# A sandwich layer on one core: a new table of slots for three engines, and a reordered tail with the last output computed tile by tile

## The diff under test

The three tables of slots (PE, ACT, DVE) are written anew: the same units in another order, some slots with up to three units and others with none. In the tail, the projection of batch 7 on PE comes ahead of `f1` 4 to 7 of batch 6, and four of the eight parts of `f2` of batch 6 come behind `gate_t` of batch 7 where two did. DVE takes the norms of batch 7 between the `f1` of batch 6. The last `f2` takes one bank for each of its four row tiles, waits for all of `f1` before the first, and is copied, normed, added and stored by single tiles where the kernel before did it by two. POOL does both halves of the first norm's deviation before those of the second.

The diff, cut: of the tables of slots only the new lines are shown.

```
--- before.py
+++ after.py
@@ -101,7 +101,7 @@
...
-        stored = [sem(f"stored{i}") for i in range(XB + 1)]
+        stored = [sem(f"stored{i}") for i in range(XB)]
...
@@ -116,6 +116,7 @@
...
+        f2_tile_ps, y2_tile_here, tile_stored = sem("f2_tile_ps"), sem("y2_tile_here"), sem("tile_stored")
...
@@ -287,6 +288,15 @@
...
+
+            def f2_last(t):
+
+                bank = banks[take(("f2", B - 1, t), y2_tile_here, t + 1)]
+                if t == 0:
+                    e.wait_ge(f1_low, 8 * B)
+                three(bank[:, 0:256], lambda a, f: inter[:, a, f, t * 128:(t + 1) * 128], lambda a, f: wo_r[:, a, f, :],
+                      range(8), True, False)
+                e.matmul(bank[:, 0:256], ones_r[:], br_r[:, BW], start=False, stop=True).then_inc(f2_tile_ps, 1)
...
@@ -311,61 +321,49 @@
...
+                f1(b - 2, 0), slot(0), f1(b - 2, 1)
+                slot(1), o_t(b - 1, 0)
+                slot(2), f1(b - 2, 2), f1(b - 2, 3), o_t(b - 1, 1)
+                slot(3)
+                slot(4)
                 slot(5), project(b - 1, 0)
                 slot(6), project(b - 1, 1)
...
+                slot(7), project(b - 1, 2), x_t(b + 1, 0), project(b - 1, 3)
+                slot(8), x_t(b + 1, 1)
+                slot(9), f1(b - 2, 4)
                 slot(10), f1(b - 2, 5)
...
+                slot(11)
+                slot(12), f1(b - 2, 6), q_k(b + 1, 0), f1(b - 2, 7)
+                slot(13), q_k(b + 1, 2)
+                slot(14)
+                slot(15), q_k(b + 1, 1), q_k(b + 1, 3)
+                slot(16), y_t(b - 1, 0)
                 slot(17), f2(b - 2, 0, 0)
...
+                slot(18), f2(b - 2, 0, 1)
+                slot(19)
+                slot(20), y_t(b - 1, 1), f2(b - 2, 1, 0)
+                slot(21), f2(b - 2, 1, 1)
+                slot(22), gate(b - 1)
+                slot(23), f2(b - 2, 2, 0)
+                slot(24), gate_t(b - 1), f2(b - 2, 2, 1)
                 slot(25), f2(b - 2, 3, 0)
...
+                slot(26)
+                slot(27), value(b + 1, 0), f2(b - 2, 3, 1)
                 slot(28), value(b + 1, 1)
...
+                slot(29)
+                slot(30), value(b + 1, 2), value(b + 1, 3)
                 slot(31), masked_t(b - 1)
             b = B - 1
...
-            for f in range(4):
-                f1(b - 1, f)
-            o_t(b, 0), o_t(b, 1)
-            for f in range(4, 8):
-                f1(b - 1, f)
-            for t in ALL:
-                project(b, t)
-            f2(b - 1, 0, 0), f2(b - 1, 0, 1), f2(b - 1, 1, 0), f2(b - 1, 1, 1)
-            y_t(b, 0), y_t(b, 1)
-            f2(b - 1, 2, 0)
-            gate(b)
-            f2(b - 1, 2, 1)
-            gate_t(b)
-            f2(b - 1, 3, 0), f2(b - 1, 3, 1)
-            masked_t(b)
-            for f in range(8):
-                f1(b, f)
-            for t in ALL:
-                f2(b, t, 0), f2(b, t, 1)
+
+            f1(b - 1, 0), f1(b - 1, 1), f1(b - 1, 2), o_t(b, 0), o_t(b, 1), f1(b - 1, 3), project(b, 0)
+            project(b, 1), project(b, 2), project(b, 3), f1(b - 1, 4), f1(b - 1, 5), f1(b - 1, 6), f1(b - 1, 7)
+            f2(b - 1, 0, 0), f2(b - 1, 0, 1), y_t(b, 0), y_t(b, 1), f2(b - 1, 1, 0), gate(b), f2(b - 1, 1, 1)
+            gate_t(b), f2(b - 1, 2, 0), f2(b - 1, 2, 1), f2(b - 1, 3, 0), f2(b - 1, 3, 1), masked_t(b), f1(b, 0)
+            f1(b, 1), f1(b, 2), f1(b, 3), f1(b, 4), f1(b, 5), f1(b, 6), f1(b, 7), f2_last(0), f2_last(1)
+            f2_last(2), f2_last(3)
@@ -399,6 +397,8 @@
             def value(b, u):
...
+                    if b == 1:
+                        e.wait_ge(late, 16)
...
@@ -443,6 +443,12 @@
...
+
+            def f2_last(t):
+                if t == 0:
+                    e.wait_ge(added[3], 4 * (B - 1))
+                e.wait_ge(f2_tile_ps, t + 1)
+                e.activation(y2[:, t, :], bank_of["f2", B - 1, t][:, 0:256], ACT.Copy).then_inc(y2_tile_here, 1)
             def f2(b, u):
...
@@ -471,56 +477,45 @@
...
+                masked_t(b - 2), slot(0), f1(b - 2, 0)
+                slot(1), f1(b - 2, 1)
+                slot(2), o_t(b - 1, 0)
                 slot(3), f1(b - 2, 2)
...
+                slot(4), f1(b - 2, 3), o_t(b - 1, 1)
+                slot(5)
                 slot(6)
                 slot(7), project(b - 1, 0)
...
+                slot(8), x_t(b + 1, 0), project(b - 1, 1)
+                slot(9)
+                slot(10), f1(b - 2, 4), x_t(b + 1, 1)
+                slot(11)
+                slot(12), f1(b - 2, 5), f1(b - 2, 6)
+                slot(13)
+                slot(14), f1(b - 2, 7), q_k(b + 1, 0)
                 slot(15), q_k(b + 1, 2)
                 slot(16), q_k(b + 1, 1)
                 slot(17), q_k(b + 1, 3)
                 slot(18)
...
+                slot(19)
+                slot(20), y_t(b - 1, 0)
+                slot(21), y_t(b - 1, 1)
+                slot(22), f2(b - 2, 0)
+                slot(23), gate(b - 1)
+                slot(24), logits(b - 1)
+                slot(25), gate_exp(b - 1)
+                slot(26)
+                slot(27)
                 slot(28)
-                if b == 0:
-                    e.wait_ge(late, 16)
...
+                slot(29), f2(b - 2, 1)
                 slot(30)
...
+                slot(31), value(b + 1, 0), value(b + 1, 1)
             b = B - 1
-            masked_t(b - 1)
-            for f in range(4):
-                f1(b - 1, f)
-            o_t(b, 0), o_t(b, 1)
-            for f in range(4, 8):
-                f1(b - 1, f)
-            project(b, 0), project(b, 1)
-            f2(b - 1, 0)
-            y_t(b, 0), y_t(b, 1)
-            gate(b), logits(b), gate_exp(b)
-            f2(b - 1, 1)
-            masked_t(b)
-            for f in range(8):
-                f1(b, f)
-            f2(b, 0), f2(b, 1)
+
+            masked_t(b - 1), f1(b - 1, 0), f1(b - 1, 1), f1(b - 1, 2), o_t(b, 0), o_t(b, 1), f1(b - 1, 3)
+            project(b, 0), project(b, 1), f1(b - 1, 4), f1(b - 1, 5), f1(b - 1, 6), f1(b - 1, 7), y_t(b, 0)
+            y_t(b, 1), gate(b), f2(b - 1, 0), logits(b), gate_exp(b), masked_t(b), f1(b, 0), f1(b, 1), f1(b, 2)
+            f2(b - 1, 1), f1(b, 3), f1(b, 4), f1(b, 5), f1(b, 6), f1(b, 7), f2_last(0), f2_last(1), f2_last(2)
+            f2_last(3)
@@ -562,7 +557,7 @@
...
             def whole_stats(i, n, b, ts):
-                e.wait_ge(stats[i], 8 * b + (4 if ts[0] else 0) + len(ts))
+                e.wait_ge(stats[i], 8 * b + 2 * ts[0] + len(ts))
...
@@ -648,8 +643,13 @@
...
+            def last_stats(t):
+                e.wait_ge(y2_tile_here, t + 1)
+                tile_stats(3, 2, y2, t)
+                whole_stats(3, 2, B - 1, (t,))
+
             def norm(i, n, dst, src, b, ts):
-                e.wait_ge(rstd[i], 3 * b + 3 if ts[0] == 0 else 3 * b + 6)
+                e.wait_ge(rstd[i], 3 * b + 3 + 3 * (ts[0] // len(ts)))
...
@@ -683,56 +683,50 @@
             for b in range(B):
                 def slot(s):
...
+                ratio(b - 1), slot(0)
+                slot(1), f1(b - 2, 0)
+                slot(2), f1(b - 2, 1)
+                slot(3), x_stats(b + 1), f1(b - 2, 2)
+                slot(4)
                 slot(5)
...
+                slot(6), f1(b - 2, 3)
                 slot(7)
                 slot(8), y_stats(b - 1, HALVES[0])
...
+                slot(9), y_stats(b - 1, HALVES[1]), x_t(b + 1, 0)
+                slot(10)
+                slot(11), x_t(b + 1, 1), f1(b - 2, 4)
+                slot(12), f1(b - 2, 5)
+                slot(13), f1(b - 2, 6), sum_stats(b - 1)
+                slot(14), q_k(b + 1, 0), f1(b - 2, 7)
+                slot(15), q_k(b + 1, 2)
+                slot(16), q_k(b + 1, 1)
+                slot(17)
+                slot(18)
+                slot(19), q_k(b + 1, 3)
+                slot(20), y_t(b - 1, 0)
+                slot(21), y_t(b - 1, 1)
                 slot(22)
...
+                slot(23), y2_stats(b - 2, HALVES[0])
+                slot(24)
+                slot(25), gate_1(b - 1)
+                slot(26), gate_2(b - 1)
+                slot(27)
                 slot(28), gate_3(b - 1)
...
+                slot(29)
                 slot(30)
...
+                slot(31), y2_stats(b - 2, HALVES[1])
             b = B - 1
-            ratio(b)
-            for f in range(8):
-                f1(b - 1, f)
-            y_stats(b, HALVES[0]), y_stats(b, HALVES[1])
-            for ts in HALVES:
-                norm(1, 1, y, y, b, ts), add(1, y, b, ts)
-                sum_stats(b, ts)
-            for ts in HALVES:
-                norm(2, 1, y, xb[:, b % XB], b, ts)
-            y_t(b, 0), y_t(b, 1)
-            gate_1(b), gate_2(b), gate_3(b)
-            y2_stats(b - 1)
-            for f in range(8):
-                f1(b, f)
-            y2_stats(b, HALVES[0]), y2_stats(b, HALVES[1])
-            for ts in HALVES:
-                norm(3, 2, y2, y2, b, ts), add(3, y2, b, ts)
+
```

(128 more changed lines are left out.)

## What the kernel has to compute

```
x: (8, 512, 256) fp32; 16 heads of 16; F = 1024; 8 experts with LoRA of rank 4
x_proj = layernorm(x) @ w_in.T + b_in            # q, k, v per head
att = softmax(einsum('blhd,bmhd->blmh', q, k) / 4, axis=2)
opt = einsum('blmh,blhd->blhd', att, v)          # v of the row itself, so each row is v times the sum of its softmax
x = x + layernorm(opt @ w_out.T + b_out)
# expert layer, on layernorm(x)
top1 = argmax(softmax(x @ gate_W.T + gate_b))
inter = relu(x @ wi_W.T + wi_b + (x @ lora_A[e].T) @ lora_B[e].T)   # e = top1 of the row
x = x + layernorm(inter @ wo_W.T + wo_b)
```

## Baseline

| | |
|---|---|
| median of 3 | 588.12 us (587.3 to 591.47) |
| profiled execution | 588.17 us, span 586.4 us |
| PE busy | 516.0 us (88%) |
| DVE busy | 482.0 us (82%) |
| ACT busy | 468.0 us (80%) |
| POOL busy | 213.5 us (36%) |

### Its profile

How to read it: one execution, slowest core, us unless ns; L and a number is a source line. 1 busy time by engine, 2 the same in 40 slices (tenths; PEclk the granted TensorE clock), 3 DMA queues, 4 the chain that set the end, 5 groups by cost and what they waited for, 6 DMA issues and landing times.

```text
span 586.4 us, 8522 instructions
## 1 busy us (share of the span) xinstructions
PE 516.0 (88%) x2640; PEld 411.7 (70%) x2640; DVE 482.0 (82%) x1021; ACT 468.0 (80%) x1252; POOL 213.5 (36%) x382
## 2 busy tenths in 40 slices
PE   2758898898999999999999899999999999895894
PEld 2635365647778777787779677877878767685784
DVE  5478989898998999889998999899988897745333
ACT  2468999899998899889998999899988998731220
POOL 8393014402440264215721383027511542153321
PEclk9958679879999999999999999999999988998998
DMA  7294522052405222522323250523052210010011
GB/s 252 73 236 120 144 73 73 15 129 72 108 0 145 73 72 73 132 68 53 109 60 84 73 144 15 130 73 94 14 144 73 65 44 1 1 37 0 1 37 36
DMA packets 22260, 46.16 MB, mean 79 GB/s; under 512 B 5077, under 2 KB 13397, under 8 KB 21592
## 3 DMA queue, kind: packets, MB, share of 16 engines
q1 hardware_dynamic: 21592, 44.77, 28.7%
q10 hardware_dynamic: 624, 0.85, 0.4%
HBM read 7.85 MB, written 4.19 MB: 21 GB/s over the span
## 4 chain that ended last, share of the span: by engine, by line
PE 42%; DVE 24%; ACT 22%; POOL 6%; issue 2%; DMA 2%; SPq 1%; ACTq 0%; POOLq 0%; DVEq 0%
PE pu L165 22%; ACT ps L382 16%; DVE nmax L532 12%; PE ps L182 9%; DVE st L562 5%; PE ps L165 4%; POOL y L754 3%; DVE inter L558 2%; POOL nmr L748 2%; ACT inter L445 2%; DVE mv L567 2%; PE pu L187 1%; PE pu L273 1%; ACT vo L402 1%; DVE qk L546 1%
## 5 line engine op out<-in xcount | busy, mean ns | idle before, releaser
L382 ACT ACTIVATE ps<-ps,nmax 128x512 f32<-128x512 f32 x512 | 342.2, 684 | 14.2 <-DVE nmax L532 13.7
L532 DVE TENSOR_REDUCE nmax<-ps 128x1 f32<-128x512 f32 x512 | 322.9, 682 | 32.0 <-PE ps L182 30.8
L182 PE MATMUL ps<-stack 128*128 128x512 f32 x512 | 194.3, 452 | 25.8 <-ACT ps L382 21.0
L182 PEld LDWEIGHTS ps<-stack 128*128 128x128 f32 x512 | 97.4, 201 | 73.3 <-ACT ps L382 54.3
L382 ACT ACTIVATION_READ_ACCUMULATOR ps<-ps,nmax 128x1 f32 x512 | 118.2, 231 | 0.0
L165 PE MATMUL pu<-yT,wi_r 128*128 128x512 f32 x336 | 88.8, 399 | 6.1 <-DVE inter L558 4.8
L165 PE MATMUL pu<-wo_r,inter 128*128 128x256 f32 x624 | 86.1, 289 | 0.0
L165 PEld LDWEIGHTS pu<-wo_r,inter 128*128 128x128 f32 x624 | 82.5, 194 | 5.1 <-DVE qk L546 1.4
L165 PEld LDWEIGHTS pu<-yT,wi_r 128*128 128x128 f32 x336 | 62.0, 188 | 22.9 <-DVE inter L558 6.4
L768 POOL TENSOR_TENSOR ml<-gs,g 128x128 f32<-128x128 f32 x8 | 3.3, 414 | 147.3 <-DVE g L649 147.3
L745 POOL TENSOR_SCALAR nmr<-mv 128x4 f32<-128x4 f32 (+1 forms) x34 | 8.1, 239 | 133.1 <-DVE mv L567 132.4
(11 more groups left out here) (117 smaller groups left out, 601.2 us busy)
## 6 DMA issues: line engine op xcount, KB each, us to landing
stack<-qk SPq DMA_DIRECT2D x248, 128.0 KB, 2.5
xb<-in_x SPq DMA_DIRECT2D x7, 512.0 KB, 3.6
out_y<-xb SPq DMA_DIRECT2D x7, 512.0 KB, 3.0
xb<-in_wo SPq DMA_DIRECT2D x1, 1024.0 KB, 7.6
vo<-in_wi SPq DMA_DIRECT2D x2, 512.0 KB, 6.9
stack<-qk SPq DMA_DIRECT2D x12, 64.0 KB, 2.0
xb<-in_x SPq DMA_DIRECT2D x4, 128.0 KB, 4.0
oT<-in_wqk ACTq DMA_DIRECT2D x1, 512.0 KB, 4.0
```

Source lines behind the costliest of these rows:

```text
L182: e.matmul(ps[i % NS][:], st[:, 1 - p, c, t * 128:(t + 1) * 128], st[:, 2, c, :], start=True, stop=True).then_inc(scored, 1)
L382: e.activation(ps[i % NS][:], ps[i % NS][:], ACT.Exp, bias=nmax[:, i % 8:i % 8 + 1], accum_out=ssum[:, b % 2, t, h:h + 1]).then_inc(exped, 1)
L532: e.tensor_reduce(nmax[:, i % 8:i % 8 + 1], ps[i % NS][:], AX_X, ALU.max, negate=True).then_inc(maxed, 1)
```

## Expected

No single engine was taken to bound the steady batches; PE sets the tail's end. Gains of 2 us from the tables and 8 from the tail gave 578 us, range 569 to 588.

## Timing with the edit

The edit saved 3.6% of the run time.

The kernel after the change takes 565.84 us (median of 4 runs, 564.62 to 567.9) against 587.71 us before: ratio 0.9636, 95% interval 0.9610 to 0.9663.

The account below looks back on a forecast made before the run.

Parts of the forecast that it names:

- the direction: Whole kernel: faster by over 1% at chance 0.72, within 1% at 0.18, slower at 0.10.
- the tail's size: Tail, 75.4 us from the last pair's end to the span's end: nearly 10 us less, 8 taken.
- the tables' gain: Steady batches under the new slot tables: 0.3 us less per batch, 2 us in all, with a wide error.
- The bound: Steady batches: a new order of the same units wins at most about 3.5 us per batch before PE is full.
- The slower way: Rival: PE bursts drain five score banks, DVE and ACT starve about 2 us in seven batches; ends at 594; slower 0.10.
- The gap ahead of the y transposes of the last batch: Tail, PE bubble of 5.9 us before batch 7's y transposes: about 3.5 us should go.
- The gap behind the gate transposes: Tail, PE bubble of about 4.8 us up to the masked transposes: four f2 parts cover it, about 4.5 us gained.
- Waiting for all of `f1` before the last `f2`: Tail: the last f2 now waits for all of f1, a loss of about 1.4 us.
- From PE's last product to the end of the span: Tail's last 7.6 us: single tiles halve copy, statistics, norm and addition, about 2 us less.
- The clock: Tail: PE's granted clock, 0.77 of full there, should rise and give about 1 us.

## Review

### Why the prediction was wrong: the direction and the tail's size held, the tables' gain was booked at an eighth

**The main cause.** Two thirds of the gain come from the new tables of slots: a steady batch fell from 62.9 to 60.4 us, mainly because PE's waits in it fell from 3.5 to 1.3 us. PE's busy time in a 62 us stretch rose from 58.4 to 60.7 us, on the same work. The last third is the tail: the new tail with the old tables took 579.3 us against 587.5. No kernel has the new tables with the old tail; their share is the step from 579.3 to 565.8.

In the table a row that begins with "and" adds its part to the kernel of the row above, and its change is against that row; the other changes are against the first row. All kernels but two have the old tail: "the tail alone" and "all tables" have the new one.

| what was new, in kernels with tables old otherwise | batch, us | change |
|---|---|---|
| nothing | 62.9 | |
| the tail alone | 62.9 | 0 |
| the sum's statistics two slots earlier | 62.7 | -0.2 |
| slots 0 to 5 | 62.3 | -0.7 |
| both of these | 62.1 | -0.9 |
| and slots 16 to 25 | 62.2 | +0.1 |
| and slots 26 to 31 | 61.7 | -0.5 |
| and slots 7 to 10 | 61.5 | -0.1 |
| and slots 11 to 16, that is, all tables | 60.4 | -1.1 |
| slots 7 to 16 alone (on DVE to 19) | 63.9 | +0.9 |

**The order of units is not a sum of separate waits.** The same slots 7 to 16 made each batch 0.9 us longer when everything else was old, and 1.26 us shorter when everything else was new. Alone they made the kernel 0.8% slower (592.96 us against 587.25). The reason is visible in the wait of one instruction. All products but the scores share three banks in turn, so a unit mostly waits for the bank of the unit three places ahead (a bank that two units fill together is passed over meanwhile). In the old order the y transposes stood where DVE had just to free the bank of the last `q_k`. With the statistics earlier, the 1.3 us wait for POOL's norm there became one of 1.1 us for that bank. With the transposes four slots apart it became 0.2 us at the transpose and 0.7 us at the first `f2`. With DVE's `q_k` early but the transposes together it became 1.8 us. Only with both orders new was it gone. In the last step, of 1.1 us, the 0.9 us of waiting for `q_k` vanished and the waits for score banks went from 1.1 to 1.3 us. By the windows PE's idle time in a batch fell by 0.8 us and its busy time by 0.3, from 59.43 to 59.17 us. Why the same products kept PE busy for less time was not tested.

**The bound was right, the booking was not.** The prediction said that a new order could win at most about 3.5 us per batch before PE is full, and then booked 0.3 us, 2 us in all. Measured are 2.5 us per steady batch, and 16.3 us ahead of the last pair. This is the step that failed: 14 us were missing from the forecast gain. The tail gave 1.5 us less than forecast, so the median came 12 us below the forecast 578. The room of 3.5 us was seen, and no wait in it was traced to its holder. The same 3.5 us of waits in a batch were there to be read in the trace before, and 2.6 of them were for a bank or an operand that DVE or POOL still held.

**The slower way did exist, by another path.** The rival was that bursts on PE starve the other engines by about 2 us in each batch. With slots 7 to 16 alone a batch did grow, by 0.9 us, but there PE waited 1.8 us for a bank that DVE held. In the whole change idle DVE time in 62 us fell from 4.6 to 2.2 us.

**The tail's size held, but not its terms.** Forecast were 8 us. With the old tables the new tail was 8.4 us shorter (75.4 to 67.0 us), in the whole change 6.5.
- The gap ahead of the y transposes of the last batch, 5.9 us, became waits of 1.2 and 0.2 us. The gain is 4.5 us where 3.5 were booked.
- The gap behind the gate transposes was mis-sized. From their end to the masked transposes 4.8 us pass in the chain, and 4.5 were booked as gain. But the old order already had two parts of `f2` there, and PE's idle time is in the timeline of the kernel before:

```profile
552.96 0.61 PE L263 MATMUL ps<-id_s,ms 128*98 128x128 f32 x4 [1.61 <-POOL ms L777]
```

  Only 1.6 us could be had. The chain names who came last, not that PE was idle meanwhile.
- Waiting for all of `f1` before the last `f2` cost 1.5 us, as forecast (1.4).
- From PE's last product to the end of the span 7.6 us became 5.4, a gain of 2.2, as forecast (2). For a single tile POOL's power took 0.57 us where it took 0.87 for two, and the store landed in 1.7 us where it took 2.1.
- The clock came back in one place and was lost in another. Before, the y transposes behind the gap ran at a granted clock of 0.50, in 1.94 us, and the eight us behind them at 0.81. From these transposes to the end of the gate product 6.0 us passed, and after the change 3.9 without the wait: 2.1 us gained where 1 was booked. The Trainium skill, in "TensorE: Matmul & The Clock Gate", Part 1, says that "the default state is throttled, and activity releases the throttle". This gap agrees: 0.50 behind 5.9 us of idle time, and 1.00 again behind some us of dense products. But now the tail opens at 0.66, where it opened at 1.00. Its first two `f1` took 2.5 and 2.4 us where 1.64 is the pace, 1.6 us lost. The tables are not the reason: with the old ones the new tail lost the same 1.6 us, at the same two `f1`.
- The new tables cost the tail 1.9 us. With the old ones its first `f1` took a `pu` bank and began 1.9 us before the last reciprocal (of the softmax sums, one in each batch); with the new ones the turn of banks puts it into a score bank, where it waits 1.1 us until the last exponential is done. When the third `f1` began, 3.0 and 4.9 us had passed since that reciprocal, which is the whole difference between the two tails. In the kernel before, the third `f1` began 2.5 us behind the reciprocal, so with the old tables the opening lost 0.5 us. With that the terms add up to the 8.4 us: 4.5 + 1.6 + 2.1 - 1.5 + 2.2 - 0.5.

### What to carry to other kernels

With a few banks taken in turn, cost an order of units by the timeline of one steady period: list every wait of the bounding engine, who holds the bank and where that unit could stand; the sum of these waits is the idle time that a new order can take out, here 3.5 us in 63, of which 2.3 were had. It is a bound and not a forecast, as one wait of 1.3 us removed alone gave 0.2. Don't judge a table by changing one part: a part that is right in the whole can be slower alone, since the wait goes to the next taker of the bank. And read a gap from the idle time of the engine, not from the distance of two links in the chain.

### What the runs showed of the hardware

In nine of the ten kernels' traces the granted clock fell to 0.50 near the start of the tail, for some 3 to 7 us, with old tables and with new ones. Only the trace of the kernel before kept 1.00 there. How much PE had worked just ahead does not tell them apart. In the kernel before and in five that fell, with the old order at the end of a batch, PE was busy for the same time in each us before the clock fell, to 0.01 us. The first `f1` of the tail, in the kernel before and in the one with the old tables and the new tail:

```profile
509.12 1.65 PE L165 MATMUL pu<-yT,wi_r 128*128 128x512 f32 x6
```

```profile
508.05 2.74 PE L166 MATMUL pu<-yT,wi_r 128*128 128x512 f32 x6
```

The stretch at 0.50 also differs in length. The kernel with all slots new but 7 to 15 and the one with all new but 11 to 16 have the same old tail, and PE was busy 8.1 of the 11 us ahead of it in both; one ran its first 5 us at 0.66 and took 77.2 us for the tail, the other ran them at 0.50 and took 78.3. What decides when the clock falls and for how long stays open. Each figure is from one profiled execution, so a difference of 1 or 2 us between two tails can be the clock and not the order.

The second of these two kernels saved 1.4 us in each steady batch and was 8.65 us ahead of the kernel before when the seventh of the eight batches had its reciprocal of the softmax sums, and it gave back 2.5 us in the last batch (61.4 against 58.9) and 2.9 in the tail (78.3 against 75.4). So a steady batch alone does not tell the time of a kernel with eight of them. How much of the loss is the clock and how much the order, where the next batch's units are missing, was not tested.
